# Two attentions of a fused model: negated row maximum in one operation, the score scale folded into stationary operands

### What is the reference?

```python
x = x + attention_a(layernorm(x))     # x: 8 x 1024 x 256
x = x + ffn(layernorm(x))
x = x + attention_b(layernorm(x))
x = x + ffn(layernorm(x))

def attention_a(h):                    # R = 64
    latent = h @ W_basis.T
    v = h @ W_v.T + b_v
    scores = einsum('bqr,bkr->bqk', latent, latent) * (1 / sqrt(R))
    att = softmax(where(causal, scores, -inf))      # one att for all heads
    return (att @ v) @ W_o.T + b_o

def attention_b(h):                    # 4 heads of 64 = HD
    q, k, v = h @ Wq + bq, h @ Wk + bk, h @ Wv + bv
    # the second half of each head of q and k is rotated by position
    score = einsum('bhqd,bhkd->bhqk', q, k) / sqrt(HD)
    return (softmax(score) @ v) @ Wo + bo
```

### What does the change do?

The row maximum is written negated by the reduction itself, and the multiplication behind it, with its semaphore, is gone. So the scale 1/8 has to be in the scores already, and the exponential has none. In attention a the stationary latents (`lat_high`, `lat_low`) are scaled when they are taken from PSUM; the moving ones (`lat_both`) are not. In attention b the query weights and the query bias are scaled once, in place, before the weights are split into high and low. The tile that held the maxima is gone, and the frequency is loaded into a free column of the shift tile instead.

```diff
@@ -479,7 +479,6 @@
         lat_low = sb("lat_low", [P, S], F32R)
         lat_both = sb("lat_both", [P, S], F32R)
         v = sb("v", [P, T, D])
-        peak = sb("row_peak", [P, T])
         shift = sb("row_shift", [P, T])
         total = sb("row_total", [P, T])
         share = sb("row_share", [P, T])
@@ -520,7 +519,7 @@
         y_full, y_emptied = sem("y_full"), sem("y_emptied")
         w_loaded, w_high_ready, w_ready = sem("w_loaded"), sem("w_high_ready"), sem("w_ready")
         lat_high_ready = sem("lat_high_ready")
-        peak_done, shift_done, share_done = sem("row_peak_done"), sem("row_shift_done"), sem("row_share_done")
+        shift_done, share_done = sem("row_shift_done"), sem("row_share_done")
 
         block = ctx.enter_context(nc.Block())
 
@@ -561,7 +560,7 @@
                 act.wait_ge(ring_s.full(key), ring_s.uses(key, i) + 1)
                 act.activation(lat_both[0:R, cols], ring_s.view(key)[0:R, 0:BANK], ACT.Copy)\
                     .then_inc(lat_high_ready, 1)
-                act.activation(lat_high[:, cols], ring_s.view(key)[:, 0:BANK], ACT.Copy)\
+                act.activation(lat_high[:, cols], ring_s.view(key)[:, 0:BANK], ACT.Copy, scale=R ** -0.5)\
                     .then_inc(lat_high_ready, 1)
 
             def exps(i, q):
@@ -571,7 +570,7 @@
                     last = ("p", q - 2, len(blocks(q - 2)) - 1)
                     act.wait_ge(ring_t.full(last), ring_t.uses(last, i) + 1)
                 act.activation(prob[:, q % 2, 0:n], ring_s.view(key)[:, 0:n], ACT.Exp,
-                               bias=shift[:, q:q + 1], scale=R ** -0.5,
+                               bias=shift[:, q:q + 1],
                                accum_out=total[:, q:q + 1]).then_inc(ring_s.emptied(key), 1)
 
             def prob_turned(i, q):
@@ -779,8 +778,10 @@
                 ps = ring_s.view(key)[:, 0:BANK]
                 dve.wait_ge(ring_s.full(key), ring_s.uses(key, i) + 1)
                 dve.wait_ge(lat_high_ready, 2 * (HALVES * i + h + 1))
-                dve.tensor_tensor(lat_both[R:P, cols], ps[R:P], high(lat_high[R:P, cols]), ALU.subtract)
-                dve.tensor_tensor(lat_low[:, cols], ps, high(lat_high[:, cols]), ALU.subtract)\
+                dve.scalar_tensor_tensor(lat_both[R:P, cols], high(lat_high[R:P, cols]), -(R ** 0.5), ps[R:P],
+                                         ALU.mult, ALU.add)
+                dve.scalar_tensor_tensor(lat_low[:, cols], ps, R ** -0.5, high(lat_high[:, cols]),
+                                         ALU.mult, ALU.subtract)\
                     .then_inc(ring_s.emptied(key), 1)
 
             def v_rows(i, n):
@@ -794,10 +795,7 @@
             def peaks(i, q):
                 key, n = ("s", q), (q + 1) * P
                 dve.wait_ge(ring_s.full(key), ring_s.uses(key, i) + 1)
-                dve.tensor_reduce(peak[:, q:q + 1], ring_s.view(key)[:, 0:n], AX.X, ALU.max)\
-                    .then_inc(peak_done, 1)
-                dve.wait_ge(peak_done, T * i + q + 1)
-                dve.tensor_scalar(shift[:, q:q + 1], peak[:, q:q + 1], -(R ** -0.5), None, ALU.mult)\
+                dve.tensor_reduce(shift[:, q:q + 1], ring_s.view(key)[:, 0:n], AX.X, ALU.max, negate=True)\
                     .then_inc(shift_done, 1)
 
             def prob_turned(i, q):
@@ -1401,7 +1399,6 @@
         UNITS, STEPS_U = 4, 8
         G = UNITS * STEPS_U
         LAST = G + 10
-        peak = sb("row_peak", [P, G])
         shift = sb("row_shift", [P, G])
         total = sb("row_total", [P, G])
         share = sb("row_share", [P, G])
@@ -1487,13 +1484,14 @@
         w_loaded, w_high_ready, w_ready = sem("w_loaded"), sem("w_high_ready"), sem("w_ready")
         angle_step, tables_ready = sem("angle_step"), sem("tables_ready")
         rope_step = sem("rope_step")
+        q_scaled = sem("q_scaled")
         part_high = sem("part_high")
         parts_copied = [[sem(f"parts_copied{pair}{c}") for c in range(HALVES)] for pair in range(2)]
-        peak_done, shift_done, share_done = sem("row_peak_done"), sem("row_shift_done"), sem("row_share_done")
+        shift_done, share_done = sem("row_shift_done"), sem("row_share_done")
 
 
         raw = qk[:, :, :].rearrange("p t c -> p (t c)")[:, 0:KD * (QK + D)].rearrange("p (k c) -> p k c", k=KD)
-        freq_b = peak[:, 0:1]
+        freq_b = shift[:, 4:5]
         base = [shift[:, n:n + 1] for n in range(4)]
         position_b = total[:, 0:T]
         exponent_b = share[:, 0:Q4]
@@ -1593,6 +1591,9 @@
         def _(act):
             act.wait_ge(w_loaded, LOADS)
             act.activation(base[0], freq_b, ACT.Exp, scale=-1.0).then_inc(angle_step, 1)
+            act.activation(raw[:, :, 0:D], raw[:, :, 0:D], ACT.Copy, scale=HD ** -0.5).then_inc(q_scaled, 1)
+            act.activation(bias_in[:, 0:D], bias_in[:, 0:D], ACT.Copy, scale=HD ** -0.5).then_inc(q_scaled, 1)
+            act.wait_ge(q_scaled, 2)
             act.activation(w_high[:, :, :], raw, ACT.Copy).then_inc(w_high_ready, 1)
             for h in range(HALVES):
                 f.act_turn(act, ring_s, 0, h)
@@ -1617,7 +1618,7 @@
                     last = ("p", g - 2, 1)
                     act.wait_ge(ring_t.full(last), ring_t.uses(last, i) + 1)
                 act.activation(prob[:, g % 2, :], ring_s.view(key), ACT.Exp, bias=shift[:, g:g + 1],
-                               scale=HD ** -0.5, accum_out=total[:, g:g + 1]).then_inc(ring_s.emptied(key), 1)
+                               accum_out=total[:, g:g + 1]).then_inc(ring_s.emptied(key), 1)
 
             def prob_turned(i, g):
                 u, _, _, hh, t = step_of(g)
@@ -1920,9 +1921,7 @@
             def peaks(i, g):
                 key = ("s", g)
                 dve.wait_ge(ring_s.full(key), ring_s.uses(key, i) + 1)
-                dve.tensor_reduce(peak[:, g:g + 1], ring_s.view(key), AX.X, ALU.max).then_inc(peak_done, 1)
-                dve.wait_ge(peak_done, G * i + g + 1)
-                dve.tensor_scalar(shift[:, g:g + 1], peak[:, g:g + 1], -(HD ** -0.5), None, ALU.mult)\
+                dve.tensor_reduce(shift[:, g:g + 1], ring_s.view(key), AX.X, ALU.max, negate=True)\
                     .then_inc(shift_done, 1)
 
             def prob_turned(i, g):
```

### What does the profiler show before the change?

How to read it: one execution, slowest core, us unless ns; L and a number is a source line. 1 busy time by engine, 2 the same in 40 slices (tenths; PEclk the granted TensorE clock), 3 DMA queues, 4 the chain that set the end, 5 groups by cost and what they waited for, 6 DMA issues and landing times. The chain is left out here.

```text
span 3448.8 us, 54437 instructions
## 1 busy us (share of the span) xinstructions
PE 3224.5 (93%) x18644; PEld 2597.9 (75%) x18644; DVE 2147.2 (62%) x4068; ACT 1405.4 (41%) x2587; POOL 1122.0 (33%) x1049
## 2 busy tenths in 40 slices
PE   7999989999999997698998989989879999999997
PEld 6778768888888886566666666666658888888886
DVE  5666647745554553778777687776747755455453
ACT  2333333333444432446454464544633333443342
POOL 2111100005776764211302113021100004676775
PEclk9999989999999998899999999999989999999999
DMA  2111132233444453202012020120122233445453
GB/s 74 61 49 49 35 106 82 89 115 87 94 99 109 94 114 58 53 1 62 25 37 61 0 61 25 37 61 0 50 89 77 91 116 75 107 94 114 97 113 46
DMA packets 200883, 242.12 MB, mean 70 GB/s; under 512 B 15936, under 2 KB 166976, under 8 KB 200768
## 3 DMA queue, kind: packets, MB, share of 16 engines
q1 hardware_dynamic: 151616, 173.59, 16.0%
q0 software_dynamic: 49152, 67.14, 11.4%
HBM read 140.02 MB, written 83.89 MB: 65 GB/s over the span
## 5 line engine op out<-in xcount | busy, mean ns | idle before, releaser
L1104 ACT ACTIVATE f_act_out<-f_bank_g 128x512 f32<-128x512 f32 x384 | 229.5, 598 | 921.1 <-PE f_bank_g L93 921.0
L1252 DVE TENSOR_TENSOR f_h<-f_bank_u,f_act_out 128x512 f32<-128x512 f32 x384 | 265.6, 692 | 383.6 <-ACT f_act_out L1104 177.6
L93 PE MATMUL f_bank_o<-f_w_high,f_h_high 128*128 128x256 f32 x1536 | 434.8, 283 | 5.9 <-DVE f_h_low L1257 5.9
L93 PE MATMUL f_bank_o<-f_w_high,f_h_low 128*128 128x256 f32 x1536 | 434.6, 283 | 0.0
L93 PE MATMUL f_bank_o<-f_w_low,f_h_high 128*128 128x256 f32 x1536 | 434.6, 283 | 0.0
L1923 DVE TENSOR_REDUCE b_row_peak<-b_bank_s 128x1 f32<-128x1024 f32 x256 | 311.8, 1218 | 29.1 <-PE b_bank_s L1726 28.9
L93 PE MATMUL f_bank_g<-f_xt_high,f_w_high 128*128 128x512 f32 x768 | 313.1, 408 | 13.1 <-DVE f_w_low L966 7.6
L1736 PE MATMUL b_bank_t<-ident,b_prob 128*128 128x128 f32 x2048 | 274.6, 277 | 52.2 <-ACT b_prob L1619 52.2
L1736 PEld LDWEIGHTS b_bank_t<-ident,b_prob 128*128 128x128 f32 x2048 | 230.9, 144 | 100.5 <-issue 50.1
L93 PEld LDWEIGHTS f_bank_o<-f_w_high,f_h_high 128*128 128x128 f32 x1536 | 294.0, 191 | 12.7 <-DVE f_h_low L1257 6.8
L93 PE MATMUL f_bank_g<-f_xt_low,f_w_high 128*128 128x512 f32 x768 | 301.7, 393 | 0.0
(11 more groups left out here) (233 smaller groups left out, 6971.3 us busy)
## 6 DMA issues: line engine op xcount, KB each, us to landing
f_tok<-xn SPq DMA_DIRECT2D x32, 512.0 KB, 4.3
f_res<-x SPq DMA_DIRECT2D x32, 512.0 KB, 3.9
f_raw<-in_L_ffn_Wg SPq DMA_DIRECT2D x32, 512.0 KB, 4.3
f_raw<-in_L_ffn_Wu SPq DMA_DIRECT2D x32, 512.0 KB, 5.3
f_raw<-in_L_ffn_Wd SPq DMA_DIRECT2D x32, 512.0 KB, 7.2
a_x<-in_x SPq DMA_DIRECT2D x8, 1024.0 KB, 5.4
x<-a_x SPq DMA_DIRECT2D x8, 1024.0 KB, 4.3
xn<-a_xn SPq DMA_DIRECT2D x8, 1024.0 KB, 4.5
```

The costliest lines, as they stand in the source:

```text
L93: ins = pe.matmul(out, a(k), b(k), start=(first and n == 0), stop=(last and n == total - 1))
L1104: act.activation(act_out[:, f % 2, :], g_bank[f % 2][:, :], ACT.Gelu).then_inc(gelu_done[f % 2], 1)
L1252: dve.tensor_tensor(h[:, f % 2, :], u_bank[f % 2][:, :], act_out[:, f % 2, :], ALU.mult)\
```

### What were the times without the change?

| | before |
|---|---|
| median of 3 runs, us | 3458.28 (3455.19 to 3458.48) |
| span of the profiled execution, us | 3448.8 |
| TensorE busy | 3224.5 us (93%) |
| VectorE busy | 2147.2 us (62%) |
| ScalarE busy | 1405.4 us (41%) |
| GpSimd busy | 1122.0 us (33%) |
| mean granted TensorE clock | 0.976 |
| row maximum in attention b (line 1923) | 256 x 1218 ns |
| scaling of it (line 1925) | 256 x 154 ns |
| scaling of it in attention a (line 800) | 64 x 154 ns |
| exponential in attention b (line 1619) | 256 x 1110 ns |

### What happened to the run time?

Run time stayed within half a per cent, down by 0.38%.

| | before | after |
|---|---|---|
| median, us | 3456.29 (3454.53 to 3458.48) | 3443.17 (3437.20 to 3449.36) |
| span of the profiled execution, us | 3448.8 | 3441.2 |
| VectorE busy, us | 2147.2 | 2100.2 |
| mean granted TensorE clock | 0.976 | 0.979 |

The ratio is 0.9962, with a 95% interval of 0.9950 to 0.9974: 13.1 us faster (9.0 to 17.3 us). The two traces differ by only 7.5 us in span.

A forecast was written before the change was run, and what follows sets the result against it. The prediction took TensorE to bound the kernel nearly everywhere. Its terms, -10.6 x 0.85 - 1 + 0.9, made about -9 us, so 3449 us, between 3441 and 3458; faster by over 0.2% with 0.60, within 0.2% 0.34, slower 0.06.

The forecast's parts named there:

- The change matters where VectorE or the path through it holds TensorE up: Second attention, first steps of each batch, before value products: in 20 us TensorE is busy 14.04 us, VectorE 18.57 us.
- Some 7 steps of a batch gain 0.19 us each: Second attention, where VectorE sets the pace: 8 batches x 7 steps x 0.19 us give 10.6 us, of which 0.85 is kept.
- The second way to the same size: Second attention: TensorE's 62 stalls on the exponential, each shortened once by 0.19 us, give 11.8 us.
- The first attention brings perhaps 1 us: First attention: removing the scaling in 64 rows gains perhaps 1 us, as TensorE hardly waits on them (3.1 us).
- The added scaling costs 0.9 us at the start: Ahead of the copy to w_high: scaling query weights and bias adds about 0.9 us, all before the first product.
- Negated reduction, exponential and the subtractions cost what they cost: Both attentions: the negated maximum and the exponential without a scale were taken to cost what they cost before.
- The strongest case against the forecast: Negating maximum or scaled subtraction runs about 0.2 us longer, steps gain nothing, kernel ends near 3460 us; no separate chance given.
- The sum: Whole kernel: -10.6 x 0.85 - 1 + 0.9, about -9 us.

### Why was the prediction right in the total and wrong in its terms?

**The outcome and its main cause.** The kernel became 13.1 us faster (ratio 0.9962, 0.9950 to 0.9974), and 10.0 us in a second timing. Two stages give it. In the second attention the removed scaling stood in a loop of VectorE and ScalarE that paces the first ten steps of each batch: a batch with the clock whole went from 143.22 to 142.27 us and the stage from 1157.1 to 1150.6 us, 6.5 us, at the same mean clock; over two traces without the removal and four with it the stage fell from 1156.9 to 1149.5 us, 7.4 us. In the first attention the stage took 483 us in both traces without the change and 475.8 to 481.0 us, 477.6 us in the mean, in five with it, 5.3 us less. There a shorter path came together with a TensorE clock that was less often at its lower level (1.2 GHz): the mean clock of six batches was 0.94 of full speed without the change and 0.97 to 0.98 with it. The stretch behind it, the first experts and the start of the second attention, gave 2.8 us back.

How the 5.3 us divide between path and clock is not shown. In the first batch, whose clock was whole with and without the change, the shorter path alone was worth 0.62 us (48.04 to 47.42 us); eight times that, an estimate, would be 5 us. In later batches whose clock fell for 6.8 us it was worth about 0.1 us, and no later batch of the unchanged first attention had a whole clock to compare with.

**The change matters where VectorE or the path through it holds TensorE up, in the first steps of a batch.** Right for the second attention. With the clock whole, the first ten steps give the whole 0.95 us of a batch (26.04 to 25.09 us from the first to the tenth reduction), and from the eleventh reduction to the last both kernels take nearly the same, 69.8 and 69.7 us. The last experts took 892 us in both traces.

**Some 7 steps of a batch gain 0.19 us each, 10.6 us in the second attention, of which 85% stay.** The step that failed. It took VectorE as what paces these steps, since it was busy 18.57 of 20 us there. Two steps took 5.80 us before and 5.61 us after: 0.19 us for a pair of steps, not for each. The loop runs reduction, exponential, high part, low part, copy, next reduction, and only the odd step's reduction is in it. Behind the even one VectorE waits for ScalarE, 0.45 us before and 0.59 us after, so what it saved there became waiting. With the operation put back on the odd steps alone a batch took 143.02 us, on the even steps alone 142.45 us, between 142.27 us without it and 143.22 us with it on all. Five pairs of steps give the 0.95 us of a batch, where the forecast had 7 x 0.19 = 1.33 us. The term was worth 6.5 us (7.4 us in the mean of the traces) and had been put at 9 us. The second way to the same size, 62 waits of TensorE for the exponential shortened by 0.19 us each, made 11.8 us: the waits, now 63, fell from 52.2 to 45.7 us in all, 6.5 us.

**The first attention brings perhaps 1 us, as TensorE waits only 3.1 us for the exponential there.** The other step that failed, as the term was put too low. That wait is even longer after the change (6.3 us), and the stage was 2.1 us shorter in the first trace of the changed kernel and up to 7.2 us in another. What a wait of TensorE costs was read at one clock. Before, the clock was 0.62 of full speed in the first 9 us of a batch, and TensorE was busy 7.97 of them; with the clock whole it was busy 6.67 of 9 us. So the slower matmuls filled time in which TensorE would else have waited. With the clock whole, the shorter path shows: 21.14 us from the first to the eighth reduction of the first batch without the change, 20.50 us with it. With the clock fallen for 6.8 us in the first steps a batch took 57.6 to 57.8 us with the change and 57.7 to 58.0 us without; with no fall, or with only one of 3.4 us that began 2 to 3 us after the first reduction, it took 56.3 to 56.7 us. Such batches were 18 of 30 with the change and none of 12 without.

The Trainium skill, on its page "TensorE: Matmul & The Clock Gate", section "What's actually happening", says that a monitor of TensorE's activity halves the clock after a stretch of little work, and that its rhythm is not tied to the kernel. The traces agree with the two levels (the granted clock was 1.00 ahead of such a fall and 0.50 in it), and with the same kernel meeting the falls differently: it took 3436 us at a mean clock of 0.981 and 3451 us at 0.976.

What decides whether the clock falls in a given batch is not shown. In the 3 us around the first reduction TensorE was busy 1.26 and 1.33 us before and 1.26 to 1.31 us after, and in the 6 us ahead 4.38 and 4.33 us; a fall came in all 12 later batches before, and after in 22 of 30, mostly shorter or later in the batch. That the first attention had the higher clock whenever it was changed is seen in eight traces, two without and six with the change. In one of the six an independent 0.15 us operation stood beside the path; it left the reductions nearly where they were (7.8 instead of 7.7 us for the fourth), and long batches came in five of six, with the same mean clock of 0.97. That is one trace and may be a draw of the falls. That the timing of the first steps decides is a guess, and the mechanism stays open.

**The added scaling costs 0.9 us at the start.** Right in its place: the two scalings lie ahead of the copy of the weights, which begins at 1385.51 us and would otherwise begin at 1384.56 us, 0.95 us earlier (start, duration, engine, line, changed kernel):

```profile
1384.56 0.61 ACT L1594 ACTIVATE b_qk<-b_qk 128x512 f32<-128x512 f32 x1
1385.08 0.40 ACT L1595 ACTIVATE b_bias_in<-b_bias_in 128x256 f32<-128x256 f32 x1
1385.51 1.48 ACT L1597 ACTIVATE b_w_high<-b_qk 128x1536 fp32r<-128x1536 f32 x1
```

The first of them begins 0.11 us after the operation ahead of it, as the copy did before. As a cost to the whole it is not seen by itself: with the second attention alone changed, the stretch that ends there took 916.2 us, against 916.3 us before. What lengthened that stretch by 1.1 to 3.5 us was present in all traces with the first attention changed, also in the one without the added scaling (918.7 us), and the forecast had nothing for it; its cause is open.

**Negated reduction, exponential and the subtractions cost what they cost.** Right: 1218, 1111 and 691 ns, against 1218, 1110 and 692 ns. The strongest case against the forecast, in which these grow by 0.2 us, did not arise.

**The sum.** -9 in the second attention, -1 in the first and +0.9 at the start made -9 us. The means of the traces gave -7.4, -5.3 and, for the whole stretch between the two, +2.8 us, which is -9.9 us, near the two timings of 10.0 and 13.1 us. The total was hit by luck, because an overestimate and an underestimate met. With the change in one attention alone the timed gains were 2.1 us (-1.0 to 5.2) for the first and 3.1 us (0 to 6.2) for the second, 5 us together and less than the two timings of the whole; by the medians alone they were 3.8 and 5.7 us. The last stage, experts that the change does not touch, took from 891.4 to 896.2 us, with 35 to 43 us at the lower clock, and that spread is as much as each part is worth. How much each attention gives is therefore read from their stages, and the timed parts leave it open within several us.

### What carries over to other kernels?

Where two engines hand work to each other, write down the loop from one instruction to its successor and count how often the removed operation stands in it; an engine that is busy 93% of a stretch may still have its small waits exactly where the saved time falls. Put an operation back on odd and on even steps: it moves the same busy time, and tells the loop from the load. In the first attention, where the clock was below 1, TensorE's wait of 3.1 us was no measure of what a shorter path was worth; compare batches at the same clock first.

### What did the runs show of the hardware?

An operation of VectorE on one column took 154 ns, and 0.19 us with its hand-over, on the path. The Trainium skill, page "VectorE: DVE Perf Modes", section "The TRN2 errata — SBUF-src ops pay a fixed extra latency per instruction", gives a fixed part of about 150 cycles for a copy on VectorE at 0.96 GHz, which makes 156 ns, an estimate; the trace agrees with its 154 ns.

A fall of the clock costs by where it lies. In the first attention of the changed kernel a batch without any took 56.4 to 56.6 us. One of 3.4 us that began 2.2 to 2.9 us after the first reduction left it at 56.3 to 56.7 us; one that began near 7 us made it 57.6 to 57.7 us, and one near 11.3 us 58.2 to 58.3 us, 1.6 to 1.8 us or about half of its length.
